# The product of exponentials and gates in a state-space stage, made for each direction by itself

**Profiler page.** One profiled execution on the slowest core, in us unless ns is written; L12 is line 12 of the kernel. 1 busy time (PEld: TensorE's weight loads), 2 busy tenths in 40 slices (PEclk: granted clock), 3 DMA queues, 4 the chain that ended last, 5 costly groups with the idle time before them and its releaser, 6 DMA issues. The chain is left out here.

```text
span 5801.2 us, 106293 instructions
## 1 busy us (share of the span) xinstructions
PE 4889.6 (84%) x43569; PEld 2162.7 (37%) x43569; DVE 4334.7 (75%) x7002; ACT 2949.2 (51%) x4614; POOL 343.3 (6%) x162
## 2 busy tenths in 40 slices
PE   3767757773999999999999996877999999999677
PEld 2454444631233332333333221323444444444323
DVE  7887785454888887888888771685888888888477
ACT  1233325351176666666666664315666666666220
POOL 0222220000000000000000002000000000000100
PEclk7878888997699999999999998888999999999879
DMA  1000000017000000000000102442111111110545
GB/s 52 2 2 2 2 2 24 23 46 190 15 12 15 15 15 24 20 15 15 15 15 15 29 7 60 117 107 81 41 35 29 41 35 29 41 35 18 127 114 134
DMA packets 92458, 234.56 MB, mean 40 GB/s; under 512 B 36736, under 2 KB 69504, under 8 KB 84608
## 3 DMA queue, kind: packets, MB, share of 16 engines
q1 hardware_dynamic: 91088, 221.38, 15.3%
q10 hardware_dynamic: 912, 6.69, 0.5%
HBM read 147.39 MB, written 80.41 MB: 39 GB/s over the span
## 5 line engine op out<-in xcount | busy, mean ns | idle before, releaser
L1050 DVE TENSOR_REDUCE attn_block_max<-PS 128x1 f32<-128x448 f32 x2800 | 1549.3, 617 | 325.6 <-PE PS L952 321.3
L1036 ACT ACTIVATE attn_probs<-PS,attn_sigma 128x896 f32<-128x896 f32 (+1 forms) x1456 | 1347.3, 975 | 635.9 <-PE PS L983 635.8
L952 PE MATMUL PS<-attn_keys,attn_queries 96*128 96x448 f16 x2800 | 1011.0, 368 | 76.4 <-DMA attn_queries<-queries_d 63.1
L983 PE MATMUL PS<-attn_queries,attn_keys 98*128 98x448 f16 x2800 | 952.6, 355 | 27.9 <-ACT attn_probs L1036 24.1
L997 PE MATMUL PS<-attn_probs,attn_values 128*32 128x448 f32 x5600 | 750.3, 552 | 2.3 <-ACT attn_probs L1036 2.3
L952 PEld LDWEIGHTS PS<-attn_keys,attn_queries 96*128 96x128 f16 x2800 | 272.9, 97 | 909.4 <-DVE attn_block_max L1050 710.9
L2426 DVE TENSOR_TENSOR mamba_mix<-mamba_ex,mamba_gs 128x896 f32<-128x896 f32 x448 | 486.2, 1085 | 18.0 <-DVE mamba_xs L2405 10.6
L2209 ACT ACTIVATE mamba_ex<-PS 128x448 f32<-128x448 f32 x896 | 438.0, 541 | 113.2 <-PE PS L2060 112.0
L983 PEld LDWEIGHTS PS<-attn_queries,attn_keys 98*128 98x128 f16 x2800 | 260.0, 98 | 260.7 <-ACT attn_probs L1036 128.5
L2072 PE MATMUL PS<-mamba_mix,mamba_xe 128*32 128x112 f32 x7168 | 269.5, 264 | 50.2 <-DVE mamba_mix L2426 45.4
L640 DVE TENSOR_TENSOR ffn_xe<-ffn_rep,PS 128x896 f32<-128x896 f32 x224 | 240.0, 1084 | 61.9 <-PE PS L427 57.7
(11 more groups left out here) (301 smaller groups left out, 7168.9 us busy)
## 6 DMA issues: line engine op xcount, KB each, us to landing
ffn_rep<-tokens_d SPq DMA_DIRECT2D x224, 224.0 KB, 4.5
mamba_taps<-tokens_d SPq DMA_DIRECT2D x64, 392.0 KB, 6.9
tokens_d<-N SPq DMA_DIRECT2D x12, 1568.0 KB, 5.1
out_d<-mamba_out SPq DMA_DIRECT2D x32, 392.0 KB
mamba_add_val<-out_d SPq DMA_DIRECT2D x16, 784.0 KB, 34.4
attn_keys<-keys_d SPq DMA_DIRECT2D x16, 588.0 KB, 5.3
attn_queries<-queries_d SPq DMA_DIRECT2D x16, 588.0 KB, 7.2
sums_d<-attn_result SPq DMA_DIRECT2D x16, 404.2 KB
```

The lines of the kernel that those rows point to most:

```text
L952: pe.matmul(ring_bank(n)[:, 0:CH], queries[u][0:PARTS, n // NCH * P:(n // NCH + 1) * P], keys[u][0:PARTS, n % NCH * CH:(n % NCH + 1) * CH] ...
L983: mm = pe.matmul(PS[:, 2 * ((s + u) % 2) + k % 2, 0:CH], keys[u][:, k * P:(k + 1) * P], queries[u][:, s // PAIRS * CH:(s // PAIRS + 1) * C ...
L1036: act.activation(probs[:, (c + u) % 2, p % 4, 0:n, :], PS[:, bank:bank + n, 0:CH], ACT.Exp, scale=sigma[:, 0:1]).then_inc(probs_ready, 1)
L1050: dve.tensor_reduce(block_max[:, n // NCH, n % NCH:n % NCH + 1], ring_bank(n)[:, 0:CH], AX.X, ALU.max).then_inc(ring_used, 1)
```

**Timings so far.**

| | before |
|---|---|
| median of 3 runs | 5801.15 us |
| profiled execution | 5802.97 us, span 5801.2 us |
| TensorE matmul, VectorE, ScalarE busy, whole span | 84%, 75%, 51% |
| state-space stage, from the first product on (4018 to 5383 us) | 1365 us |
| there: TensorE matmul busy | 1311.17 us |
| there: VectorE busy | 1146.08 us |
| there: ScalarE busy | 877.49 us |
| there: granted TensorE clock | 1.00 |
| the product, L2426 | 448 instructions, 486.2 us, 1085 ns each |

**Computes.**

```python
def _ssd(xh, dt, A, Bm, Cm):
    xc, dAc, Bc, Cc = (rc(xh * dt[..., None]), rc(dt * A), rc(Bm), rc(Cm))
    Lmat = jnp.exp(_segsum(dAc.transpose(0, 1, 3, 2)))
    Y_diag = jnp.einsum('bcln,bcsn,bchls,bcshp->bclhp', Cc, Bc, Lmat, xc)
    ...
    return (Y_diag + Y_off).reshape(b, l, h, p)

h_f = _mamba3(x, fwd_in_proj, ...)
h_b = _mamba3(x[:, ::-1, :], bwd_in_proj, ...)[:, ::-1, :]
return h_f + h_b
```

**Patch.** The product is made by two instructions, one for each direction, and each counts up `mix_done`. The outputs of a chunk wait for the product of a direction before the first matmul that reads it, not for both before the first matmul. Each half of the product waits for its own exponential. The other waits on `mix_done` count in directions.

```diff
@@ -2064,10 +2064,11 @@
                 if r == 0:
                     after(pe, "xe_done", N + 1)
                     after(pe, "y_done", N)
-                after(pe, "mix_done", N * CB + r + 1)
                 for odd in range(2):
                     for g in range(QUAD):
                         d, h = divmod(2 * g + odd, MH)
+                        if h == 0:
+                            after(pe, "mix_done", (N * CB + r) * DIRS + d + 1)
                         lanes = CB * QUAD * C * odd + (QUAD * r + g) * C
                         mm = pe.matmul(PS[C * g:C * g + C, 7, r * CHUNK:(r + 1) * CHUNK], xe[:, s, lanes:lanes + C], mix[:, r % 2, d, h, :],
                                        start=odd == 0, stop=odd == 1)
@@ -2203,7 +2204,7 @@
 
             def exps(b, n, r):
                 step = step_of(b, n) * CB + r
-                after(act, "mix_done", step - 1)
+                after(act, "mix_done", (step - 1) * DIRS)
                 for d in range(DIRS):
                     after(act, "e_ready", step * DIRS + d + 1)
                     act.activation(ex[:, r % 2, d].rearrange("p h l -> p (h l)"), PS[:, 5 + d, 0:CH], ACT.Exp).then_inc(S["exp_ready"], 1)
@@ -2218,7 +2219,7 @@
             def g_move(b, u, n):
                 N = step_of(b, n)
                 after(act, "g_ready", N + 1)
-                after(act, "mix_done", (N - 1) * CB)
+                after(act, "mix_done", (N - 1) * CB * DIRS)
                 act.activation(gs[:, half(u, n)].rearrange("p d r l -> p d (r l)"), PS[:, 0:2, 0:CH], ACT.Copy).then_inc(S["g_moved"], 1)
 
             def square(b, n):
@@ -2420,10 +2421,11 @@
                 N = step_of(b, n)
                 if r == 0:
                     after(dve, "g_moved", N + 1)
-                after(dve, "exp_ready", (N * CB + r + 1) * DIRS)
                 after(dve, "o_ready", N * CB + r - 1)
-                g = gs[:, half(u, n), :, r, :].unsqueeze(2).to_broadcast([P, DIRS, MH, CHUNK])
-                dve.tensor_tensor(mix[:, r % 2], ex[:, r % 2], g, ALU.mult).then_inc(S["mix_done"], 1)
+                for d in range(DIRS):
+                    after(dve, "exp_ready", (N * CB + r) * DIRS + d + 1)
+                    g = gs[:, half(u, n), d, r, :].unsqueeze(1).to_broadcast([P, MH, CHUNK])
+                    dve.tensor_tensor(mix[:, r % 2, d], ex[:, r % 2, d], g, ALU.mult).then_inc(S["mix_done"], 1)
 
             def y_sum(b, n):
                 N, k = step_of(b, n), n % NB
```

**After the run.** Change in run time: +0.18%.

The changed kernel takes 5812.58 us (median of 18 runs) where the kernel before takes 5802.28 us (18 runs). The ratio is 1.0018 with a 95% interval of 1.0012 to 1.0024, so it is slower by 0.18%: some 10 us, with an interval of 7 to 14 us.

What follows compares the result with a forecast made beforehand. The prediction took the matrix engine and VectorE to hand the path to each other in the state-space stage, neither bounding alone. It summed 16 + 3 + 1 = 20 us more, so 5821 us, range 5804 to 5840 us.

Steps and rivals of the forecast that it cites:

- The price of an added instruction: State-space stage, VectorE: each product in two halves takes 0.067 us more issue, 0.27 us a step, at most 30 us.
- Three of four products swallowed: In 51 of 112 steps, waits before y swallow three products' cost; only the first, ahead of xd, counts: 3 us.
- The early matmuls win nothing: Matrix engine, outputs: at most about 0.1 us won by case, taken back by the wait for xd; counted as nothing.
- 1 us for the added waits in the matrix engine's queue: State-space stage, matrix engine: the added waits in its queue cost 1 us.
- VectorE sets the pace in about 60 steps: State-space stage: in roughly 60 of 112 steps all the added issue counts, 60 x 0.27 = 16 us.
- The likeliest side: Whole kernel: slower by over 0.3%, chance 0.55, against 0.38 for within 0.3% and 0.07 for faster by over 0.3%.

**Why the direction and the mechanism held, and one term was mis-sized.**

The main cause: each of the 448 products became two VectorE instructions, and each added instruction costs 0.067 us of issue. The gate starts 1.07 us behind a product of two halves where it started 1.00 us behind one of 896 elements. From one `y` (the sum of a step's outputs) to the next, this comes to 0.27 us in the 30 steps in which VectorE never waits for another engine, and to 0.07 us in nearly all the others, where only the first of the four products lies on the path. The state-space stage grew by 12.93 us. With the products in four instructions it grew by 41.22 us, against 40 us worked out by this rule.

Point by point:

- **The price of an added instruction, 0.067 us of issue: right.** With two and four instructions the gate's distance from the product's start rose from 1.00 to 1.07 and 1.20 us. Added-up durations would have misled: 896 x 620 ns are 555.5 us and 448 x 1085 ns are 486.1 us, which makes 69 us more, because the recorded durations overlap the next start. The product's busy time, in which overlaps count once, rose by 31.6 us (486.2 to 517.8 us), close to 448 x 0.067 = 30 us. The Trainium skill, "Vector Engine (DVE) Microarchitecture Reference", section 5.2 "Measured stream behaviour on trn2", gives about 75 ns for each instruction after queue overlap; the traces here show 67 to 70 ns (0.07 us for one added instruction, 0.20 us for three), and they decide.
- **Three of four products swallowed where `y` waits for the outputs, the one ahead of `xd` paid: right.** With only the products of chunks 1 to 3 in halves, the steps at five of the seven places of an image kept their median length to 0.01 us. With only the product of chunk 0 in halves, those five grew by 0.06 to 0.07 us.
- **The early matmuls win nothing: right.** With the outputs waiting for both halves again, the kernel took 5815.95 us (ratio 1.0017, against 1.0018 for the change), and the stage was the same to 0.20 us. The wait for direction 1 stands ahead of the third of a chunk's eight output matmuls, so only two can go early. The waits by direction brought the exponents behind the outputs forward by 0.10 us (2.32 against 2.42 us after `y`), but the states behind them start 2.94 us after `y` in both: `xd` sets them. The wait for `xd` took it all, 56.8 us against 45.8 us. One size was read too small: 45.1 us in 93 cases is what matmuls waited for the product before, and weight loads waited another 48.2 us in 33.
- **1 us for the added waits in the matrix engine's queue: not there.** No row gave this size. With one wait for both halves the stage took 1368.01 us, and 1367.81 us with a wait by direction.
- **VectorE sets the pace in about 60 steps, 16 us: the term that was mis-sized.** The prediction counted as such all steps in which `y` does not wait for the outputs. They are 30, the third and fourth of the seven steps of 15 images: 30 x 0.27 = 8.1 us. The last image prepares no next one, and `y` waits in these steps too. In the second and fifth step `y` doesn't wait either in 15 images, but an instruction that prepares the next image does, for the matrix engine (39.5 us in 15 cases before) or for ScalarE (27.6 us in 16 cases before), and that wait takes in three products as well as the wait of `y` would. In the fifth step it shrank from 1.69 to 1.48 us, and to 1.07 us with four instructions.
- **Halves that start behind their own exponential: not counted.** In the last step of the stage VectorE waits for ScalarE's exponentials ahead of products 2 and 3, 1.53 us before and about 0.5 us after. That step became shorter by 0.78 us. With the outputs waiting for both halves it became shorter by 0.74 us, so the gain doesn't come from the outputs' waits.

With the counts put right, 30 x 0.27 + 81 x 0.067 = 8.1 + 5.4 = 13.5 us. The last step takes 0.85 us off (0.78 us shorter in place of 0.07 us longer), which leaves 12.7 us; the stage measures 12.93 us. The whole kernel measures 10 us, 7 to 14 us. The forecast was 20 us, 5821 us, in a range of 5804 to 5840 us; 5812.58 us lies in it, but the cost is half of the forecast. The likeliest side that it named, slower by over 0.3%, was not it: the time went up by 0.18%.

**What to carry to other kernels.**

Before you split an instruction so that a consumer can start earlier, look at what stands right behind the wait that is to shrink. Here it was a tensor made by the very engine that pays for the split, and that wait took the gain back. The split did pay in the one step in which its own engine waited for the inputs (0.78 us).

To price work added to an engine in a repeated step, count the steps with no idle time anywhere on that engine between two fixed points, not the steps with no idle time at one chosen instruction. Take the price from the distance between starts, not from the durations.

**What the runs showed of the hardware.**

- A VectorE product of f32 from SBUF records 1085, 620 and 385 ns for 896, 448 and 224 elements, but to the start of the next instruction it takes 1.00 us once, 1.07 us for two halves and 1.20 us for four quarters: about 0.07 us by instruction beside the elements. The Trainium skill, "VectorE: DVE Perf Modes", section "The TRN2 errata — SBUF-src ops pay a fixed extra latency per instruction", has (N + 151) / 0.96 ns for the duration of an fp32 `tensor_tensor` add, by which we estimate 1091 and 624 ns for 896 and 448 elements; the traces of this product agree within 1%.
- A busy matrix engine can be a waiting one. The outputs kept their 7168 records at 265 ns, but their busy time rose from 269.5 to 308.6 us: the records overlap less where a wait falls in the middle of the group. With one wait for both halves it is 269.2 us, with the stage as long to 0.20 us.
